# A transformer decoder layer on one core: routing stages packed into fewer slots, and the second norm written once

**Profiler page.** How to read it: one execution, slowest core, us unless ns; L and a number is a source line. 1 busy time by engine, 2 the same in 40 slices (tenths; PEclk the granted TensorE clock), 3 DMA queues, 4 the chain that set the end, 5 groups by cost and what they waited for, 6 DMA issues and landing times. The chain is left out here.

```text
span 963.2 us, 23090 instructions
## 1 busy us (share of the span) xinstructions
PE 822.4 (85%) x7560; PEld 655.1 (68%) x7592; DVE 721.1 (75%) x1995; ACT 684.0 (71%) x2437; POOL 657.4 (68%) x714
## 2 busy tenths in 40 slices
PE   3579999999999999899998899978888669899990
PEld 2467777777777777677777777767666347677760
DVE  4658888888888877888889888879965336755674
ACT  3368888888888887888888788857778325454564
POOL 4487766777777777777777677755678714577771
PEclk7799999999999999999999999989999659999995
DMA  4000317900000000000000000000001151114434
GB/s 130 6 7 13 120 33 133 94 19 15 13 8 12 7 16 7 13 7 12 14 10 12 7 13 7 16 4 7 7 26 42 48 141 35 34 55 138 141 102 131
DMA packets 63507, 39.81 MB, mean 41 GB/s; under 512 B 15936, under 2 KB 60224, under 8 KB 63392
## 3 DMA queue, kind: packets, MB, share of 16 engines
q1 hardware_dynamic: 58848, 28.89, 13.8%
q0 software_dynamic: 4544, 9.45, 2.9%
HBM read 21.51 MB, written 16.81 MB: 40 GB/s over the span
## 5 line engine op out<-in xcount | busy, mean ns | idle before, releaser
L407 POOL TENSOR_TENSOR crossed<-raw,sinT 128x512 f32<-128x512 f32 x128 | 162.8, 1282 | 147.4 <-ACT raw L528 141.5
L513 ACT ACTIVATE prob<-ps,negmax 128x128 f32<-128x128 f32 x512 | 181.3, 386 | 72.1 <-DVE negmax L690 72.1
L521 ACT ACTIVATE xprob<-ps,xmax 128x128 f32<-128x128 f32 x512 | 136.1, 415 | 2.8
L401 POOL TENSOR_TENSOR prob<-prob,recip 128x512 f32<-128x512 f32 x128 | 132.0, 1043 | 4.2 <-DVE recip L695 4.0
L1761 POOL DMA_INDIRECT answered<-ysb,goes_to x78 | 76.8, 984 | 58.3 <-DVE ysb L1852 42.8
L513 ACT ACTIVATION_READ_ACCUMULATOR prob<-ps,negmax 128x1 f32 x512 | 115.6, 226 | 0.0
L690 DVE TENSOR_REDUCE negmax<-ps 128x4 f32<-128x512 f32 x128 | 84.0, 678 | 31.5 <-PE ps L990 31.5
L924 PE MATMUL ps<-ident,xprob 128*128 128x128 f32 x514 | 82.3, 284 | 15.3 <-DVE xprobT L652 6.5
L528 ACT ACTIVATE raw<-ps 128x512 f32<-128x512 f32 x128 | 80.1, 626 | 15.7 <-POOL crossed L407 10.3
L962 PE MATMUL ps<-xT_hi,w_lo 128*128 128x256 f32 x256 | 81.7, 319 | 7.2 <-DVE qR L702 6.1
L416 POOL TENSOR_TENSOR kR<-kR,crossed 128x512 f32<-128x512 f32 x60 | 76.7, 1278 | 14.0 <-DVE kR L702 12.9
(11 more groups left out here) (224 smaller groups left out, 2259.5 us busy)
## 6 DMA issues: line engine op xcount, KB each, us to landing
xg<-placed SPq DMA_DIRECT2D x8, 528.0 KB, 5.8
yq<-answered SPq DMA_DIRECT2D x8, 512.0 KB, 5.6
placed<-fw_hi SPq DMA_DIRECT2D x1, 3008.0 KB, 18.6
xf<-in_x SPq DMA_DIRECT2D x32, 64.0 KB, 2.7
xres<-in_x SPq DMA_DIRECT2D x32, 64.0 KB, 1.9
cx<-in_ctx SPq DMA_DIRECT2D x32, 64.0 KB, 1.8
out_y<-yo SPq DMA_DIRECT2D x8, 256.0 KB, 2.4
placed<-fw_hi SPq DMA_DIRECT2D x1, 1984.0 KB, 25.7
```

The costliest lines, as they stand in the source:

```text
L401: nc.gpsimd.tensor_tensor(prob[:, n], prob[:, n], recip[:, n, :, None].broadcast_to([128, 4, S]), ALU.mult).then_inc(normed, 1)
L407: nc.gpsimd.tensor_tensor(crossed[n % 2][:], raw[n % 2][:, ::-1], sinT[:, :, None, :].broadcast_to([128, 2, 2, S]), ALU.mult).then_inc(sin ...
L513: last = nc.scalar.activation(prob[:, n, j, :], bank(name)[:, j * S:(j + 1) * S], ACT.Exp, bias=negmax[:, n, j:j + 1], accum_out=sums[:, n ...
L521: last = nc.scalar.activation(xprob[:, n, g, :], bank(name)[:, g * S:(g + 1) * S], ACT.Exp, bias=xmax[:, n, g:g + 1])
```

**Old kernel.**

| | before |
|---|---|
| time, median of 3 runs | 965.68 us (963.95 to 969.04) |
| time of the profiled execution | 965.04 us |
| its span | 963.2 us |
| busy PE, PEld, DVE, ACT, POOL | 822.4, 655.1, 721.1, 684.0, 657.4 us |
| 98.3 to 509 us (slots 5 to 23): busy PE, DVE, ACT, POOL | 383.2, 341.3, 342.6, 311.1 of 410.7 us, clock 1.00 |
| 509 to 677.6 us (slots 24 to 31): the same | 150.5, 145.6, 131.8, 113.7 of 168.6 us, clock 0.96 |
| 677.6 to 770 us (slots 32 to 35): the same | 71.7, 57.4, 62.7, 69.1 of 92.4 us, clock 0.88 |
| 770 to 963.2 us (experts): the same | 151.1, 114.6, 92.6, 102.8 of 193.2 us, clock 0.89 |

**Computes.**

```python
x = layernorm(x + self_attention(x))              # 16 heads of 64, rope on 32 of the 64, causal
x = layernorm(x + cross_attention(x, ctx, masks)) # 16 query heads of 8, 4 key/value heads
x = layernorm(x + ffn(x))

def ffn(x):
    scores = (x @ router_w.T + router_b) / max(temperature, 0.1)     # 8 experts
    for _ in range(3):                                               # Sinkhorn
        scores = scores - logsumexp(scores, axis=-1)   # over experts
        scores = scores - logsumexp(scores, axis=-2)   # over the 128 tokens of a sequence
    gates = exp(scores); gates = gates / (sum(gates, -1) + 1e-8)
    top_w, top_i = top_k(gates, 2); top_w = top_w / (sum(top_w) + 1e-8)
    all_out = (relu(x @ wg[e]) * (x @ wp[e])) @ wo[e]  # for each expert e, 256 inner
    return x + sum(all_out[top_i] * top_w)
```

**Change tried.**

- The second norm is written once, into `x2_all`, the wide table of rows; the separate tile `x2` is gone, and the transposition in front of the router reads the table.
- The copy of one mask column into `qm` is gone; ScalarE and VectorE read `qm_all` directly. The memset of `scratch` in `moments` is gone.
- The 31 stages of the Sinkhorn part lie at four marks a slot, two stages to a mark (VectorE's and then ScalarE's or TensorE's), in slots 24 to 27; they had reached from slot 24 to the start of 29. The stages behind them, from GATES to TABLE, lie in slots 28 to 31; they had begun in slot 29.
- There are four marks now, a to d, and some lie elsewhere in the lists.

```diff
             def moments(b, st, mv, st_ready, done):
                 dve.wait_ge(st_ready, b + 1)
-
-                nc.vector.memset(scratch[:], 0.0)
                 nc.vector.bn_aggr(mv[:], st[:]).then_inc(done, 1)
 
-            def normalise(b, y, mv, rs, dst, kept, rs_ready, done):
+            def normalise(b, y, mv, rs, dst, rs_ready, done):
                 dve.wait_ge(rs_ready, b + 1)
-                for d in (dst, kept) if kept is not None else (dst,):
-                    last = nc.vector.tensor_scalar(d, y[:], mv[:, 0:1], rs[:, 0:1], ALU.subtract, ALU.mult)
-                last.then_inc(done, 1)
+                nc.vector.tensor_scalar(dst, y[:], mv[:, 0:1], rs[:, 0:1], ALU.subtract, ALU.mult).then_inc(done, 1)
...
-                nc.vector.tensor_copy(qm[:], qm_all[:, bass.ds(b, 1)])
...
# VectorE's list of a slot
-                    if on(c):
-                        copy(s, "c.PT0", xprobT[:, 0].rearrange("p j s -> p (j s)"))
                     for stage_ in marked("dve", s, "a"):
                         routing.dve(dve, 0, stage_)
+                    if on(c):
+                        copy(s, "c.PT0", xprobT[:, 0].rearrange("p j s -> p (j s)"))
...
                         copy(s, "v.V0", v[1 - p][:, 0:COLS])
+                    if on(c):
+                        divide(s, c)
+                    if on(k):
+                        recip_fill(s, 2)
+                        copy(s, "k.PT0", probT[:, 0].rearrange("p j s -> p (j s)"))
                     for stage_ in marked("dve", s, "c"):
                         routing.dve(dve, 0, stage_)
-                    if on(c):
-                        divide(s, c)
-                    if on(k):
-                        recip_fill(s, 2)
-                        copy(s, "k.PT0", probT[:, 0].rearrange("p j s -> p (j s)"))
                     if on(a):
                         cross_rope(s, a, p)
...
                     if on(c):
-                        normalise(c, y2, mv2, rstd2, x2[:], x2_all[:, bass.ds(c, 1), 0:D].rearrange("p a d -> p (a d)"), rstd2_ready, x2_ready)
-                    for stage_ in marked("dve", s, "e"):
+                        normalise(c, y2, mv2, rstd2, x2_all[:, c, 0:D], rstd2_ready, x2_ready)
+                    for stage_ in marked("dve", s, "d"):
                         routing.dve(dve, 0, stage_)
                     if on(a):
                         cross_k(s)
...
# TensorE's list: mark a now ahead of xprob_transpose(2), b behind values(0),
# c behind qk(3) instead of ahead of qk(1), d behind out_proj
-                    done("c.XT", transpose(free("c.XT")[:, 0:S], x2[:]))
+                    done("c.XT", transpose(free("c.XT")[:, 0:S], x2_all[:, c, 0:D]))
...
# ScalarE's list: mark b behind the copy of c.OT, c behind cross_hi, d behind raw_copy(3)
...
-_S = [[SINK * _it + _k for _k in range(SINK)] for _it in range(SINKHORN_ITERS)]
-MARKS = {
-    "dve": {(24, "a"): [_S[0][0]], (24, "c"): [_S[0][2]], (24, "e"): [_S[0][4]],
-            (25, "a"): [_S[0][6]], (25, "c"): [_S[0][8]], (25, "e"): [_S[1][0]],
-            (26, "a"): [_S[1][2]], (26, "c"): [_S[1][4]], (26, "e"): [_S[1][6]],
-            (27, "a"): [_S[1][8]], (27, "c"): [_S[2][0]], (27, "e"): [_S[2][2]],
-            (28, "a"): [_S[2][4]], (28, "c"): [_S[2][6]], (28, "e"): [_S[2][8]],
-            (29, "b"): [GATES], (29, "d"): [TOP0],
-            (30, "a"): [TOP1], (30, "c"): [WEIGHT], (30, "e"): [ENDS],
-            (31, "a"): [PLACE], (31, "c"): [SLOT], (31, "e"): [TABLE]},
...
+MARKS = {"dve": {}, "act": {}, "pe": {}}
+for _k in range(SINK * SINKHORN_ITERS + 1):
+    _at = (24 + _k // 2 // 4, "abcd"[_k // 2 % 4])
+    MARKS["dve" if _k % 2 == 0 and _k < SINK * SINKHORN_ITERS else "pe" if _k % SINK in (5, 9) else "act"][_at] = [_k]
+MARKS["dve"] |= {(28, "a"): [GATES], (28, "c"): [TOP0], (29, "a"): [TOP1], (29, "c"): [WEIGHT], (30, "a"): [ENDS],
+                 (30, "c"): [PLACE], (31, "a"): [SLOT], (31, "c"): [TABLE]}
+MARKS["pe"] |= {(29, "d"): [COUNT]}
```

More of the change, by code:

```diff
@@ L184, in attention_phase @@
         xr = sb("xr", [128, XH + XG, XK])
-        qm = sb("qm", [128, 1])
         xq_pad = sb("xq_pad", [128, GRP, 128], F32R)
@@ L212, in attention_phase @@
         rstd2 = sb("rstd2", [128, 1])
-        x2 = sb("x2", [128, D])
         x2T = sb("x2T", [128, S])
@@ L538, in cross_hi @@
                 nc.scalar.activation(xq_parts[:, :, 0:2, 0:XK], xr[:, 0:XH, None, :].broadcast_to([128, XH, 2, XK]),
-                                     ACT.Copy, scale=qm[:, 0:1])
+                                     ACT.Copy, scale=qm_all[:, b:b + 1])
                 nc.scalar.activation(xk_parts[:, :, 0:3:2, 0:XK], xr[:, XH:XH + XG, None, :].broadcast_to([128, XG, 2, XK]),
@@ L560, in slot @@
                         exp_fill(s, k, 1)
+                    if on(c):
+                        copy(s, "c.OT", xoT[:].rearrange("p c s -> p (c s)"))
                     for stage_ in marked("act", s, "b"):
                         routing.act(act, 0, stage_)
-                    if on(c):
-                        copy(s, "c.OT", xoT[:].rearrange("p c s -> p (c s)"))
                     if on(k):
@@ L577, in slot @@
                         cross_hi(a)
+                    for stage_ in marked("act", s, "c"):
+                        routing.act(act, 0, stage_)
                     if on(f):
@@ L581, in slot @@
                         copy(s, "k.PT2", probT[:, 2].rearrange("p j s -> p (j s)"))
-                    for stage_ in marked("act", s, "d"):
-                        routing.act(act, 0, stage_)
-                    if on(k):
                         copy(s, "k.PT3", probT[:, 3].rearrange("p j s -> p (j s)"))
@@ L592, in slot @@
                         raw_copy(s, 3)
+                    for stage_ in marked("act", s, "d"):
+                        routing.act(act, 0, stage_)
                     if on(c):
@@ L596, in slot @@
                         xexp_fill(s, a, 0)
-                    for stage_ in marked("act", s, "e"):
-                        routing.act(act, 0, stage_)
-                    if on(a):
                         xexp_fill(s, a, 1)
@@ L778, in cross_lo @@
                 dve.wait_ge(xhi_ready, b + 1)
-                nc.vector.scalar_tensor_tensor(xq_parts[:, :, 2, 0:XK], xr[:, 0:XH], qm[:, 0:1],
+                nc.vector.scalar_tensor_tensor(xq_parts[:, :, 2, 0:XK], xr[:, 0:XH], qm_all[:, b:b + 1],
                                                xq_parts[:, :, 0, 0:XK].bitcast(F32), ALU.mult, ALU.subtract)
@@ L783, in cross_lo @@
                 nc.vector.tensor_copy(xk_parts[:, :, 0, XK], kb_all[:, bass.ds(b, 1)].broadcast_to([128, XG]))
-                nc.vector.tensor_copy(xq_parts[:, :, 0, XK], qm[:, 0:1].broadcast_to([128, XH])).then_inc(xlo_ready, 1)
+                nc.vector.tensor_copy(xq_parts[:, :, 0, XK], qm_all[:, b:b + 1].broadcast_to([128, XH])).then_inc(xlo_ready, 1)
             def slot(s, r, f, v_, k, a, c):
@@ L792, in slot @@
                         moments(a, st1, mv1, st1_ready, mv1_ready)
+                    for stage_ in marked("dve", s, "a"):
+                        routing.dve(dve, 0, stage_)
                     if on(c):
                         copy(s, "c.PT0", xprobT[:, 0].rearrange("p j s -> p (j s)"))
-                    for stage_ in marked("dve", s, "a"):
-                        routing.dve(dve, 0, stage_)
                     if on(f) and p == 0:
@@ L801, in slot @@
                     if on(a):
-                        normalise(a, y1, mv1, rstd1, x1c[1 - p][:], None, rstd1_ready, x1_ready)
+                        normalise(a, y1, mv1, rstd1, x1c[1 - p][:], rstd1_ready, x1_ready)
                     if on(k):
@@ L825, in slot @@
                         copy(s, "v.V0", v[1 - p][:, 0:COLS])
-                    for stage_ in marked("dve", s, "c"):
-                        routing.dve(dve, 0, stage_)
                     if on(c):
@@ L832, in slot @@
                         copy(s, "k.PT0", probT[:, 0].rearrange("p j s -> p (j s)"))
+                    for stage_ in marked("dve", s, "c"):
+                        routing.dve(dve, 0, stage_)
                     if on(a):
@@ L839, in slot @@
                         moments(c, st2, mv2, st2_ready, mv2_ready)
-                    for stage_ in marked("dve", s, "d"):
-                        routing.dve(dve, 0, stage_)
                     if on(f):
@@ L869, in slot @@
                         add_bias(s, c)
-                    for stage_ in marked("dve", s, "f"):
-                        routing.dve(dve, 0, stage_)
                 else:
@@ L1111, in slot @@
                         scores()
+                    for stage_ in marked("pe", s, "a"):
+                        routing.pe(pe, 0, stage_)
                     if on(c):
@@ L1115, in slot @@
                         qk(0)
-                    for stage_ in marked("pe", s, "a"):
-                        routing.pe(pe, 0, stage_)
                     if on(a):
@@ L1127, in slot @@
```

(14 more changed lines are left out.)

**Estimate beforehand.** The prediction took TensorE to bound slots 4 to 31. It took 14 us of gains off 965.7 us and added 1.5 us for denser stages and drains, giving 953 us, 8 times in 10 between 945 and 961.

**Effect.** The kernel now needs 1.7% less time.

| | before | after |
|---|---|---|
| time, median of 5 runs | 965.68 us (963.95 to 969.04) | 950.28 us (948.7 to 951.67) |
| ratio to before, 95% interval | | 0.9832 (0.9815 to 0.9849) |
| span of the profiled execution | 963.2 us | 949.8 us |
| busy PE, DVE, ACT, POOL | 822.4, 721.1, 684.0, 657.4 us | 826.7, 682.5, 677.5, 656.4 us |

The changed kernel is 1.7% faster. VectorE is busy 38.6 us less (721.1 - 682.5), the median falls by 15.4 us.

What follows compares the result with a forecast made beforehand.

Steps and rivals of the forecast that it cites:

- the main cause: Ahead of the cross-attention scores: the norm's second copy delays the spread k; TensorE's gap there totals 13.9 us over 24 slots.
- what it said of the new marks: Sinkhorn in four slots costs 1 to 2 us with drains; at worst sixteen marks stall TensorE 1 to 1.5 us each.
- What makes the copy slow: Second norm, 1.26 and 1.27 us a write against 0.34 us: taken to be held by GpSimd's pair of rope products.
- That the length at this place is what costs, not VectorE's work: Slots 4 to 31: a change on VectorE pays only where TensorE waits for it, as at the cross-attention scores.
- the memsets and the mask copy would bring nothing: On VectorE: these (0.14 us) fill time that it has to spare.
- The term for the slots before 24: Gap ahead of the cross-attention scores in the slots before 24: about 5 us gained.
- the drain: Together with what lies before 120 us: 2 us gained.
- The term for the slots with routing: Eight slots with routing stages: some 7 of 9.1 us gap gained, as only four keep a stage ahead of the spread.
- the denser Sinkhorn stages and the drains: Sinkhorn in four slots instead of five lengthens other waits, and drains of banks lose part of TensorE's gain: 1 to 2 us.

**Why the prediction held, and which terms were off.**

The prediction was 953 us with a range of 945 to 961; the measured time is 950.28 us. It had the main cause right; the terms for two groups of slots were too small, and what it said of the new marks was wrong.

**The main cause: the second copy of the norm, ahead of the spread of k** (VectorE's operation that writes `xkT`, an input of the cross-attention scores)**.** The prediction said that VectorE writes the second norm twice, each time in 1.27 us instead of 0.34 us, and that this holds up the spread of k and with it TensorE's cross-attention scores. With the norm written once and the stages left at their old marks the kernel takes 948.2 us against 966.2 us, which is the whole gain. The gap ahead of the scores fell from 13.9 us to 1.4 us (120 to 650 us), and the regular slots from 21.39 and 21.17 us to 20.84 and 20.63 us. The spread starts 0.70 us earlier in a regular slot (1.15 to 0.45 us behind the norm's first copy), as forecast. The second copy also carried the signal for TensorE's transposition of the norm, but that stands behind the first scores in TensorE's list: in one slot before the copy ended at 420.23 us, the scores began at 420.93 us and the transposition at 421.47 us. So it was the spread that TensorE waited for.

**What makes the copy slow: GpSimd.** The prediction took this from the coincidence of the ends. The trace of the kernel before has its own counterexample. In slot 29 the routing had delayed things, and GpSimd had finished just ahead of the norm. The timeline, GpSimd first:

```profile
643.01 1.34 POOL L416 TENSOR_TENSOR kR<-kR,crossed 128x512 f32<-128x512 f32 x1 [1.01 <-DVE kR L702]
```

```profile
643.15 1.23 DVE L783 CAST xk_pad<-kb_all 128x4 fp32r<-128x4 f32 x1
644.29 0.17 DVE L784 CAST xq_pad<-qm 128x16 fp32r<-128x16 f32 x1
644.37 0.34 DVE L729 TENSOR_SCALAR x<-y,mv,rstd 128x128 f32<-128x128 f32 x1
644.63 0.34 DVE L729 TENSOR_SCALAR x_all<-y,mv,rstd 128x128 f32<-128x128 f32 x1
```

Both copies take 0.34 us here, and the one that GpSimd holds is a cast of four columns, 1.23 us until 644.38, where GpSimd ends at 644.35. (In slot 19 the same cast takes 0.16 us.) From slot 32 on, where GpSimd sends rows and computes no rope, the norm takes 0.34 us in all four slots of both kernels. The Trainium skill, page "SBUF — State Buffer", section "Who interferes with whom", says that VectorE and GpSimd share a pair of ports, that `tensor_scalar`, `copy` and `cast` can need it, and that the later of the two blocks until the first has ended. The trace agrees: 1.31 us for the second copy with an end 0.07 to 0.09 us behind GpSimd's in slots 5 to 23, against 0.34 us alone. The page also says that an instruction with one SBUF input outside the two-port modes isn't held; the statistics agree, four in 0.86 us beside a running GpSimd operation.

**That the length at this place is what costs, not VectorE's work:** confirmed. With four statistics put in the copy's place the spread came 0.26 us later and the slot grew by 0.10 us; with the held copy 0.70 us later and by 0.55 us (slot 10). In both kernels the scores start 0.10 us behind the end of the spread, without either 0.23 us behind it. With the same four statistics early in the next slot VectorE was busy 22.5 us more and the kernel took 948.6 us, no longer than the changed one. It is not free everywhere: the norm's second copy put early in the next slot cost 0.45 us in five of the slots 5 to 23. That the memsets and the mask copy would bring nothing also held: with only these taken away the ratio is 1.0 (0.9988 to 1.0011).

**The term for the slots before 24 was too small.** The prediction gave 5 us to these slots and 2 us to what lies before 120 us and to the drain. It took the 13.9 us of gaps less the 9.1 us of the stretch from 500 to 700 us as all that the regular slots had. But the first number ends at 650 us and the second at 700 us, so the difference leaves too little. The gap ahead of the scores from 119 to 446 us alone is 7.0 us in 15 slots, 0.47 us each, and 19 slots with it make 8.9 us. Measured: 9.0 us (412.1 to 403.1), in which slot 8 was 1.0 us longer than its like in the execution with the norm once. The drain (slots 32 to 35 and what follows) gave nothing: 258.6 us before, 259.8 us after.

**The term for the slots with routing had its gap right and the rest wrong.** The prediction gave these slots 7 us from the gap ahead of the scores, and took off 1 to 2 us for the denser Sinkhorn stages and the drains. The gap did fall by 7.2 us, from 8.6 to 1.4 us. Its reading of the marks was a little off: before, a stage stood directly ahead of the spread in seven of these eight slots (not in slot 29), and after in three (24 to 26), not four. The slots gained 8.3 us (194.2 to 185.9 in slots 24 to 31), not 5 to 6 us. The denser stages cost far more than 1 to 2 us, 9.3 us in slots 24 to 28 on top of the norm written once, and the stages behind them, spread over four slots, gave back 10.0 us in 29 to 31, a term that the prediction didn't have. That two terms of this size nearly cancel was luck for the sum. Part of both goes with TensorE's clock: before, slots 29 to 31 were granted 0.88, 0.93 and 0.94 on average, after 1.00; slot 28 fell from 1.00 to 0.93.

In the profiled executions slots 5 to 31 gained 17.3 us, where the whole sum of the prediction had 12.5 us. The spans differ by only 13.4 us, as slot 4 and slots 32 to 35 took 3.5 us more after than before, which the change is not shown to have caused.

**So the marks add nothing that was measured on top of the norm:** 950.28 us with them, 948.23 us without, with overlapping intervals of the ratio. By themselves, with the norm still written twice, they gain 0.6% (959.8 against 966.2 us), because packing costs less in slots that the norm already held up: 4.3 us in place of 9.3 us. This account of the interaction is read from the slots' lengths and from TensorE's waits, and not shown by a run of its own; Sinkhorn stages at the old marks together with the late stages at the new ones, which it suggests as the better of both, wasn't tried.

**What to carry to other kernels.**

Compare the mean duration of one instruction form between its places in a kernel: 1.27 us here and 0.34 us there for the same shape is a wait that no list of waits shows, and the engine whose operation ends at the same moment, time after time, is the first suspect. What such an operation is worth is found at the next hand-over to the bounding engine, by how late that comes, and not from busy time: 22.5 us of extra work on VectorE cost nothing that the total shows in one place, and a copy of 1.3 us a slot cost 0.55 us a slot in another. Two improvements that act on the same slots have to be measured singly too, as their gains need not add.

**What the runs showed of the hardware that was not expected.**

- Four statistics of 128 columns behind each other take 0.86 us, 0.21 us each, where a single one is shown with 0.30 us; time added in a chain on VectorE is less than the sum of single durations.
- A cast of four columns took 1.23 us beside a GpSimd operation on 512 columns, and 0.16 us in slot 19: how long it was held did not go by its own size.
- In slot 25 of the kernel before, TensorE stood idle for 1.86 us ahead of the scores (550.83 to 552.69 us). From about 553.4 us on the granted clock was 0.50, 1.2 GHz, until about 556.8 us, and then 1.00 again; over the slot that is a mean of 0.93, and the next slot was at 1.00 throughout. In slot 25 of the changed kernel, 24.05 us long, an idle stretch of 1.40 us at the same place was followed by no fall. The two slots of before:

```profile
533.12:557.52 24.40, 21.89 (x212) 17.90 (x213) 20.37 (x52) 20.21 (x77) 16.98 (x18) 0.93 0.02 7
557.52:579.32 21.80, 20.70 (x217) 16.93 (x218) 19.09 (x51) 17.21 (x65) 15.05 (x17) 1.00 0.05 14
```
